# Five expert weight pieces staged in dead q/k weights, zero products before a transposed row maximum, and one piece moved to the first layer

## The diff under test

The tile of the q/k weights serves as five more staging places once all heads have been projected; all piece transfers are issued in the attention stage; five places with two counts (two transfers, then three). Seventeen pieces are handled in the attention. `("wo", 0)` moves to the first layer, which takes pieces from step 11 on. Ten zero products of 512 columns stand ahead of the first `maxima_rows`.

```diff
-        pieces = [("wqk", m) for m in range(2 * DC)] + [("wv", m) for m in range(DC)]
-        PIECES_FROM = 12
+        pieces = [("wqk", m) for m in range(2 * DC)] + [("wo", 0)] + [("wv", m) for m in range(DC)]
+        PIECES_FROM = 11
...
+        ROWS_FILL = 10
...
+                pe.wait_ge(tile_on_act, 3)
+                fill(FB[1], ROWS_FILL)
                 maxima_rows(0)
...
+SPARES = 5
...
+        self.spare = wqk[:, :, :, :].rearrange("p m a n -> p (m a n)").bitcast(F32)
+        self.spare_loaded = [sem(f"spare_loaded{k}") for k in range(2)]
...
-        self.order = ([("wo", 0)] + [("wqk", m) for m in (2, 3, 0, 1)] + [("wo", 1)] + [("wv", c) for c in range(DC)]
+        self.order = ([("wqk", m) for m in (2, 3, 0, 1)] + [("wo", 1)] + [("wv", c) for c in range(DC)]
...
-        self.early = H1
+        self.early = H1 + 1
...
+    def slot(self, i):
+        if H1 <= i < H1 + SPARES:
+            k = i - H1
+            late = k >= SPARES // 2
+            return (self.spare[:, k * PIECE1:(k + 1) * PIECE1], self.spare_loaded[late],
+                    16 * (SPARES - SPARES // 2 if late else SPARES // 2))
+        turn = i if i < H1 else i - SPARES
+        return self.stage[:, turn % 2, :], self.loaded[turn % 2], 16 * (turn // 2 + 1)
...
     def load(self, sp, i):
-        if i >= 2:
+        if 2 <= i < H1:
             sp.wait_ge(self.lo_done, i - 1)
+        elif i >= H1 + SPARES:
+            sp.wait_ge(self.lo_done, i - SPARES - 1)
...
     def high(self, act, i):
-        act.wait_ge(self.loaded[i % 2], 16 * (i // 2 + 1))
+        _, loaded, count = self.slot(i)
+        act.wait_ge(loaded, count)
...
-                for i in range(pieces.early + 2):
+                for i in range(len(pieces.order)):
+                    if i == H1:
+                        for j in range(2):
+                            sp.wait_ge(p_mm[j], NI)
                     if 2 <= i < H1 + 2:
                         turn(i - 2)
                     pieces.load(sp, i)
...
-                    if n % 4 == 0:
+                    if n % 4 == 0 and n:
                         pe.wait_ge(pieces.lo_done, pieces.count("wo", n // 4))
...
-                for i in range(pieces.early + 2, len(pieces.order)):
-                    pieces.load(sp, i)
```

More of the change, by code:

```diff
@@ L219, in network @@
         wo = sb("wo", [P, 2, H1, D], F16)
-        layer0(nc, A, x, xT, mine, ident, ident_b, zeros, eps_tile, fp4, wqk, wv, bqkv, psum)
+        layer0(nc, A, x, xT, mine, ident, ident_b, zeros, eps_tile, fp4, wqk, wv, wo, bqkv, psum)
         xo = sb("xo", [P, 2, DC, OWN], F16)
@@ L251, in __init__, with layer0 @@
         self.each_hi, self.each_lo = sb("each_hi", [P, 3, P], BF16), sb("each_lo", [P, 3, P], F16)
-def layer0(nc, A, x, xT, mine, ident, ident_b, zeros, eps_tile, fp4, wqk1, wv1, bqkv, psum):
+def layer0(nc, A, x, xT, mine, ident, ident_b, zeros, eps_tile, fp4, wqk1, wv1, wo1, bqkv, psum):
     SC = HD0 ** -0.5
@@ L352, in piece_parts @@
             cols = slice(0, STAGE)
+            if w == "wo":
+                return tuple(wo1[:, a, 0:STAGE // D, :].rearrange("p h d -> p (h d)") for a in range(2))
             return (wqk1[:, m, 0, cols], wqk1[:, m, 1, cols]) if w == "wqk" else (wv1[:, 0, m, cols], wv1[:, 1, m, cols])
@@ L512, in _ @@
                         sp.wait_ge(a_lo[i % 2], i // 2)
-                    sp.dma_start(stage[:, i % 2, :], A["wqk1" if w == "wqk" else "wv1"][
-                        m * P:(m + 1) * P, 0:STAGE]).then_inc(a_loaded[i % 2], 16)
+                    if w == "wo":
+                        sp.dma_start(stage[:, i % 2, :].rearrange("p (h d) -> p h d", d=D),
+                                     A["wo1"][0:STAGE // D * P, :].rearrange("(h p) d -> p h d", p=P)).then_inc(a_loaded[i % 2], 16)
+                    else:
+                        sp.dma_start(stage[:, i % 2, :], A["wqk1" if w == "wqk" else "wv1"][
+                            m * P:(m + 1) * P, 0:STAGE]).then_inc(a_loaded[i % 2], 16)
                     if i == 1:
@@ L1196, in __init__ @@
         w2 = [("w2", k) for k in range(len(W2ROWS))]
-        self.order = ([("wo", 0)] + [("wqk", m) for m in (2, 3, 0, 1)] + [("wo", 1)] + [("wv", c) for c in range(DC)]
+        self.order = ([("wqk", m) for m in (2, 3, 0, 1)] + [("wo", 1)] + [("wv", c) for c in range(DC)]
                       + [("wo", 2), ("wo", 3)] + w13[0] + w2[0:2])
         self.order += w13[1] + w2[2:]
-        self.early = H1
+        self.early = H1 + 1
     def count(self, *piece):
         return self.order.index(piece) + 1
+    def slot(self, i):
[6 more added lines that the diff above has]
+        return self.stage[:, turn % 2, :], self.loaded[turn % 2], 16 * (turn // 2 + 1)
     def place(self, i):
         kind, k = self.order[i][0:2]
-        A, full = self.A, self.stage[:, i % 2, :]
+        A, full = self.A, self.slot(i)[0]
         if kind in ("wqk", "wv"):
@@ L1237, in load @@
             full = full.rearrange("p (c d) -> p c d", d=D)
-        sp.dma_start(full, src).then_inc(self.loaded[i % 2], 16)
+        sp.dma_start(full, src).then_inc(self.slot(i)[1], 16)
     def high(self, act, i):
-        act.wait_ge(self.loaded[i % 2], 16 * (i // 2 + 1))
+        _, loaded, count = self.slot(i)
+        act.wait_ge(loaded, count)
         _, full, hi, _ = self.place(i)
@@ L1245, in low @@
     def low(self, eng, i):
-        eng.wait_ge(self.loaded[i % 2], 16 * (i // 2 + 1))
+        _, loaded, count = self.slot(i)
+        eng.wait_ge(loaded, count)
         eng.wait_ge(self.hi_done, i + 1)
```

## The program it belongs to

```python
# x: (4, 512, 256) f32
for layer in (0, 1):
    xn = layernorm(x)
    x = x + attention(xn) * silu(ffn(xn))
# layer 0: 16 heads of 16, causal; ffn = down(gelu(gate) * up), hidden 2048, 4-bit weights with scales
# layer 1: 16 heads of 128, causal, q/k/v/o weights (256 x 2048, 2048 x 256) in f32;
#   ffn = 16 routed experts (176 wide, 4 chosen) + shared experts (352 wide):
#   h = silu(xn @ w1) * (xn @ w3); out = sum over experts of share * (h @ w2)
```

## The kernel as it stood

| | us |
|---|---|
| three runs | 338.13, 338.86, 340.22 |
| profiled execution, its own time | 338.21 |
| its span, slowest core (1) | 336.5 |
| spans of cores 0 to 7 | 333.1, 336.5, 331.9, 333.3, 333.6, 330.9, 334.7, 332.2 |
| granted clock of cores 0 to 7 | 0.982, 0.959, 0.985, 0.977, 0.964, 0.979, 0.964, 0.979 |
| TensorE busy | 298.7 (89% of the span) |
| VectorE, ScalarE, GpSimd busy | 250.9, 211.4, 187.2 |
| 800 KB expert transfer, issue to landing (median of 8) | 4.5 |

### Its profile

One profiled execution on the slowest core, in us unless ns is written; L12 is line 12 of the kernel. 1 busy time (PEld: TensorE's weight loads), 2 busy tenths in 40 slices (PEclk: granted clock), 3 DMA queues, 4 the chain that ended last, 5 costly groups with the idle time before them and its releaser, 6 DMA issues. The chain is left out here.

```text
span 336.5 us, 6502 instructions; the slowest of 8 cores (330.9 to 336.5 us)
## 1 busy us (share of the span) xinstructions
PE 298.7 (89%) x2373; PEld 195.7 (58%) x2373; DVE 250.9 (75%) x590; ACT 211.4 (63%) x369; POOL 187.2 (56%) x123
## 2 busy tenths in 40 slices
PE   6696989999879897999896999979989888998994
PEld 2243234545535454556454778657757666887883
DVE  5848746979979856788779778889887726769443
ACT  4958864779755766675576867666877727545422
POOL 8656962555537447661237566465678754656100
PEclk9789676999999999999999999999999979999999
DMA  7541264000003002120066776646797970560000
GB/s 188 156 126 48 58 142 177 3 2 1 2 0 124 2 28 97 69 67 2 0 225 111 184 149 141 182 116 151 187 197 197 179 223 20 196 190 18 0 2 31
DMA packets 40724, 33.57 MB, mean 100 GB/s; under 512 B 27890, under 2 KB 35572, under 8 KB 40692
## 3 DMA queue, kind: packets, MB, share of 16 engines
q1 hardware_dynamic: 40692, 33.15, 37.9%
HBM read 25.58 MB, written 1.25 MB: 80 GB/s over the span
## 5 line engine op out<-in xcount | busy, mean ns | idle before, releaser
L88 PE MATMUL bank<-s_xT,b_wffn 128*128 128x512 f16 x192 | 49.7, 400 | 4.1 <-DVE b_g L1095 4.1
L1252 POOL TENSOR_TENSOR s_w<-s_stage_pieces,s_w 128x1600 f16<-128x1600 f32 (+2 forms) x13 | 39.4, 3034 | 14.3 <-ACT s_w L1243 13.5
L572 POOL TENSOR_TENSOR b_pT<-b_ex,b_pT 128x1280 f16<-128x1280 f32 x16 | 41.9, 2617 | 9.6 <-ACT b_pT L414 9.6
L1369 POOL TENSOR_TENSOR a_pn<-a_ex,a_pn 128x768 f16<-128x768 f32 x16 | 26.2, 1640 | 32.1 <-DVE a_pn L1639 26.3
L402 POOL TENSOR_TENSOR b_hT<-b_gp,b_hT 128x512 f16<-128x512 f32 x15 | 19.2, 1281 | 37.4 <-ACT b_hT L923 37.4
L917 ACT ACTIVATE b_ex<-bank 128x512 f32<-128x512 f32 (+1 forms) x48 | 21.8, 526 | 28.8 <-PE bank L636 28.7
L88 PE MATMUL bank<-s_xo,s_w 128*128 128x256 f16 x300 | 35.9, 276 | 0.0
L88 PEld LDWEIGHTS bank<-s_xo,s_w 128*128 128x128 f16 x300 | 29.8, 99 | 3.8
L88 PEld LDWEIGHTS bank<-s_xT,b_wffn 128*128 128x128 f16 x192 | 17.6, 102 | 24.1 <-DVE b_g L1095 5.2
L987 DVE CUSTOM_DVE_ANT_0 b_masked<-bank,b_causal 128x512 bf16<-128x512 f32 (+1 forms) x64 | 27.3, 485 | 2.6 <-PE bank L604 2.6
L1545 ACT ACTIVATE a_ex<-a_ex,a_nbias 128x512 f32<-128x512 f32 (+1 forms) x32 | 19.6, 613 | 12.6 <-DVE a_nbias L1625 12.3
(11 more groups left out here) (228 smaller groups left out, 698.6 us busy)
## 6 DMA issues: line engine op xcount, KB each, us to landing
s_stage_pieces<-in_w SPq DMA_DIRECT2D x8, 800.0 KB, 4.5
s_stage_pieces<-in_w SPq DMA_DIRECT2D x4, 768.0 KB, 5.4
b_stage<-in_wqk SPq DMA_DIRECT2D x4, 512.0 KB, 3.3
s_stage_pieces<-in_wo SPq DMA_DIRECT2D x4, 512.0 KB, 4.0
s_stage_pieces<-in_wqk SPq DMA_DIRECT2D x4, 512.0 KB, 4.1
fp_scale_hi<-scale_rows_hi SPq DMA_DIRECT2D x6, 256.0 KB
fp_scale_lo<-scale_rows_lo SPq DMA_DIRECT2D x6, 256.0 KB
b_stage<-in_wv SPq DMA_DIRECT2D x2, 512.0 KB, 4.0
```

The lines of the kernel that those rows point to most:

```text
L88: mm = pe.matmul(out, lhs[c][a], rhs[c][b], start=start and c == 0 and i == 0, stop=stop and c == n - 1 and i == 2, skip_group_check=True)
L572: pool.tensor_tensor(pT[:, h % 2, 1, :], ex[:, h % 2, :], pT[:, h % 2, 0, :], ALU.subtract).then_inc(p_lo, 1)
L1252: eng.tensor_tensor(lo, full, hi, ALU.subtract).then_inc(self.lo_done, 1)
L1369: pool.tensor_tensor(pn[:, n % 2, 1, :], ex[:, n % 2, :], pn[:, n % 2, 0, :], ALU.subtract).then_inc(pn_lo, 1)
```

## A guess before measuring

TensorE was taken as the bound, by a row-maxima wait with half-clock products after it and by mixture waits. Terms -2.5 - 2.7 - 1.0 + 1.5 + 0.5 = -4.2 us gave 334.7 us, range 331.5 to 338.8.

## On the chip

Slower: a run takes 1.1% more time than it did.

The changed kernel takes 342.84 us (median; 341.93 to 343.78), the kernel before 339.54 us beside it; ratio of the times 1.0111, 95% interval 1.0059 to 1.0163. It is slower by 1.1%. In some executions the cores of one or both dies show a lower clock than the others: one of the four runs of the kernel before (366.57 us) was such, and the ratios leave such runs out; in the comparison of the first four experiments every run of the kernel before was such, so these four are read by the length of stretches, on cores whose clock was not lowered, and not by their times.

A forecast was written before the change was run, and what follows sets the result against it.

The forecast's parts named there:

- zero products, clock in the first layer: First layer's row maxima: ten zero products fill the 1.92 us wait and keep the clock up; 2.5 us off slowest core.
- waits in the mixture, and two conversions fewer: Mixture: transfers without a buffer wait remove two TensorE waits, 2.7 us; two pieces fewer convert there, 1 us.
- seventeenth piece ahead of the last output: End of attention: its high half precedes the last output in ScalarE's order, awaiting a late transfer; plus 1.5 us, partly covered.
- extra piece in the first layer: First layer: costs ScalarE and VectorE about 1 us each where TensorE waits on them; plus 0.5 us.
- second and third wait: Mixture: TensorE's waits for the hidden values' low half, 1.2 and 1.5 us, removed; the first stays.
- The rival that the prediction named: Clock dips at next short wait, seventeenth piece holds last output a whole transfer: not faster, 340 us; within 1% given 0.40.

The follow-up runs named there:

- first four experiments: Changed kernel with one edit each: a semaphore each for the first two spare places; sixteen attention pieces; output weight piece back in second layer; no zero products. Read by stretches.

## Looking back

### Why the prediction was wrong

**The main cause.** The change makes the kernel slower because one expert weight piece more, the seventeenth, is converted in the second layer's attention stage, ahead of the last attention output in ScalarE's program, and waits there for a semaphore count that takes in a second transfer, issued only after the last turn of the probabilities (the transposing transfer of the last head). ScalarE stands 7.5 us at it on the slowest core, TensorE 4.0 us for the last output, and GpSimd's 3.2 us low half then holds the end of the stage. From the last scores to the mixture's start the cores take 22.6 us on the mean instead of 17.6. With only that piece's conversion moved into the mixture, and every transfer as in the changed kernel, it is 18.0 us and the kernel takes 337.2 us, ratio to the kernel before 0.9947 (0.9905 to 0.9990) instead of 1.0111. With the piece left in the attention but waiting for its own transfer alone, the stretch is as short (18.0 us), yet the mixture then takes 1.9 us longer than in the changed kernel, since a count of three transfers still holds ScalarE 4.7 us there on one core. So it takes both, the place and the shared count, and of the two the place is the better one to mend: from the last scores to the last SiLU 67.3 us against 70.0, where the kernel before has 69.9.

**The sum, term by term** (mean of the eight cores, profiled executions):

| term | forecast | measured |
|---|---|---|
| zero products, clock in the first layer | -2.5 | 0.0 (59.9 us to the third hidden chunk, before and after) |
| waits in the mixture, and two conversions fewer | -3.7 | -2.2 (52.3 to 50.1) |
| seventeenth piece ahead of the last output | +1.5 | +5.0 (17.6 to 22.6) |
| extra piece in the first layer | +0.5 | +1.8 (12.9 to 14.7) |
| attention before that | 0 | -0.6 (94.8 to 94.2) |
| sum | -4.2 | +4.0 (spans: +4.2, 333.3 to 337.5) |

The sum leaves out some tenths between these stretches. The forecast was for the slowest core, the measured terms are means of all eight; the slowest core's span rose by 4.7 us, from 336.5 to 341.2.

**The step that failed** is the seventeenth piece's delay, put at +1.5 us and measured at +5.0: "I estimate 1.5 us of delay, which TensorE partly covers with expert products". The mechanism was seen and its size was not worked out, though the trace of before had it:

```profile
271.52 1.44 SPq L1388 DMA_TRANSPOSE a_pt<-a_pn  x1
...
279.58 0.38 PE L1789 MATMUL bank<-s_xT,s_zeros 128*128 128x512 f16 x1 [0.32 <-PEq L1343]
```

The last turn was issued at 271.5 us and took 1.4 us to issue; a transfer behind it, with the 4.5 us that was the median there, lands at 277.5, and the conversion takes 1.5 us: 279.0 where the output had gone at 276.7. The low half, 3.2 us of GpSimd, then ends at 282.2, where the mixture had begun at 279.6. That is already 2.6 us, with a lone transfer. In the burst this transfer, the second into the spare places, took 7.0 us from issue to landing on the slowest core, which makes most of the rest. The low half at the stage's border was not in the sum at all. TensorE's expert products covered little: it still stood 4.0 us. The next largest misses are the zero products, put at -2.5 us and measured at 0.0, and the extra piece in the first layer, put at +0.5 and measured at +1.8.

**The zero products** ahead of the first row maxima did what they were put in for, and no gain came of it. They fill the 1.9 us wait, and the stretch at 1.2 GHz (granted clock 0.50) that had followed it is gone on the slowest core; but 12 us later TensorE waits 1.7 us for row maxima, and the granted clock from 46 to 60 us is then 0.54, where it was 0.75 before. With the zero products alone taken out of the changed kernel the first hidden chunk starts 0.8 us later and the third comes 0.2 us earlier; in six traces of kernels with them that place comes at 58.9 to 60.2 us on the mean, in the two without at 59.7 and 59.9, so a gain of a few tenths is neither shown nor ruled out. The prediction took 2.5 us off the slowest core because three cores had the long slow stretch and the slowest was among them; but one of these three spanned 333.6 us, next to 333.3 of a core without it, and which cores have it differs in each trace, so it was no property of that core.

**The mixture** gained as foreseen in kind: the transfers without a wait for a buffer were to remove the second and third wait for the hidden values' low half and leave the first. All three, 3.7 us before, are gone on the slowest core; the first went with the late start of the mixture, for it is there again (1.0 us) where the seventeenth piece is converted in the mixture. Of the 3.7 us forecast for the mixture 2.2 are left on the mean. On all eight cores the longer idle time at the border is followed by products at half the clock: the first 12 take 2.5 to 2.8 us instead of 1.47.

**The extra piece in the first layer** was taken for 0.5 us and cost 1.8 us on the mean of the cores. Its high half takes 1.08 us of ScalarE ahead of the activation in a step where TensorE already waited 0.92 us for that chain; the wait became 1.85 us on all eight cores, and the clock fell behind it, so that on the slowest core six products took 2.74 us instead of 1.47. With the piece put back alone, the stretch was 12.9 us again on every core. It doesn't follow that putting it back speeds the mended kernel up: with both mended the kernel took 339.2 us (ratio 1.0016, 0.9978 to 1.0054), because the second layer then has a transfer more, SyncE was at its last two issues until 279.5 us on one core, and the mixture started 4.8 us after the last output product on the mean instead of 2.1.

**The rival that the prediction named**, the clock dipping at the next short wait and the seventeenth piece holding the last output for a whole transfer, is what happened, with 340 us named and 342.8 measured; a time slower by over 1% had been given a chance of 0.05.

**The shared counts** have to be waited for in full. The Trainium skill, in "DMA: Bandwidth & Descriptors", section "Why a DMA increments its semaphore by 16 and not by 1", says that with two transfers in flight on one semaphore an intermediate count doesn't tell that the first has landed, and that a semaphore for each buffer in flight mends it. No run here shows the early count; what a count for several transfers costs is shown: ScalarE stands 7.5 us at the seventeenth piece with two transfers in one count, and 0.6 us (on another core) in the kernel that counts its transfer by itself.

### What to carry to other kernels

A piece of background work belongs behind the critical work of the same engine, above all in the last step of a stage: place it where its data has landed, not where there is room for it, and count every engine's last instruction, SyncE's issues too, as part of the stage's border. When several transfers share a count, the first consumer waits for the last of them. Before filling a wait to keep the clock up, look for the next wait behind it: here one of 1.7 us took the gain away. And an instruction ahead of a chain on which TensorE already waits can cost more than its own length when the clock falls behind the wait: 1.8 us here for one of 1.08.

### What was not expected of the hardware

- SyncE's issue of the last transfer of the stage, 128 KB, took 1.9 to 4.2 us with a burst of four larger ones just ahead of it, and 3.6 to 6.0 us with one more in between, where in the kernel before it took 0.34 us. The 800 KB transfer issued before the burst took 0.6 to 1.6 us. It is an engine's time like any other: from the last output product to the mixture the cores take 1.4 us on the mean in the kernel before, 2.1 with one transfer behind the burst and 4.8 with two.
- A wait of TensorE of 0.92 us left the clock up on all eight cores, and one of 1.85 us at the same place was followed by slower products on all eight. On the slowest core the granted clock fell to 0.50 at 116.8 us, as the 1.85 us wait ended, and at 45.1 us, as a wait of 1.66 us ended; in the kernel before it fell at 35.9 us, 2.2 us after the end of a wait of 1.92 us (33.74 us). So the price of a wait stands in the rows behind it, not in the wait's own.
